# A linear-attention and gated-FFN block on one core: scaled tiles spread over three units, and operands of the next pair prepared in another order

**Trace summary.** How to read it: one execution, slowest core, us unless ns; L and a number is a source line. 1 busy time by engine, 2 the same in 40 slices (tenths; PEclk the granted TensorE clock), 3 DMA queues, 4 the chain that set the end, 5 groups by cost and what they waited for, 6 DMA issues and landing times.

```text
span 828.5 us, 10413 instructions
## 1 busy us (share of the span) xinstructions
PE 776.4 (94%) x3457; PEld 616.3 (74%) x3457; DVE 631.2 (76%) x906; ACT 366.8 (44%) x613; POOL 472.4 (57%) x352
## 2 busy tenths in 40 slices
PE   6898999999998798799999999977999999999996
PEld 3684786886786586678888888856888888888885
DVE  5877573773788748889889778798778778778858
ACT  3646555655655433443544524333344343344321
POOL 4437427627627819736546445779753653652694
PEclk9998999999999999899999999989999999999999
DMA  8864213413742344224233123302421321321032
GB/s 246 175 151 155 101 52 112 155 51 110 204 80 90 96 121 100 37 67 77 52 76 56 41 58 51 115 14 107 97 46 43 65 44 42 67 43 33 0 102 101
DMA packets 199191, 71.16 MB, mean 86 GB/s; under 512 B 174428, under 2 KB 176480, under 8 KB 199144
## 3 DMA queue, kind: packets, MB, share of 16 engines
q1 hardware_dynamic: 182632, 66.39, 31.7%
q10 hardware_dynamic: 16512, 4.19, 2.3%
HBM read 57.94 MB, written 12.60 MB: 85 GB/s over the span
## 4 chain that ended last, share of the span: by engine, by line
PE 74%; DVE 14%; issue 5%; ACT 4%; POOL 2%; DMA 1%; SPq 0%; ACTq 0%; DVEq 0%; POOLq 0%
PE bank L651 23%; PE bank L653 22%; PE bank L652 22%; DVE u L1781 3%; DVE u L1820 2%; DVE stage L1580 1%; PE bank L762 1%; PE bank L784 1%; DVE bx_lo L1555 1%; DVE val L1459 1%; DVE inv L1473 1%; DVE xh L1411 1%; PE bank L785 1%; ACT val L1050 1%; DMA xa<-_attn_hidden_states_dram 1%
## 5 line engine op out<-in xcount | busy, mean ns | idle before, releaser
L651 PE MATMUL bank<-bx_hi,aw_hi 128*128 128x512 f32 x452 | 178.3, 395 | 9.4 <-DVE f_lo L1589 6.7
L653 PE MATMUL bank<-bx_hi,aw_lo 128*128 128x512 f32 x452 | 177.7, 393 | 0.0
L652 PE MATMUL bank<-bx_lo,aw_hi 128*128 128x512 f32 x452 | 177.5, 393 | 0.0
L651 PE MATMUL bank<-f_hi,hd_hi 128*128 128x512 f32 x256 | 101.5, 397 | 8.0 <-DVE g L1848 4.6
L651 PEld LDWEIGHTS bank<-bx_hi,aw_hi 128*128 128x128 f32 x452 | 85.8, 190 | 28.8 <-issue 10.1
L653 PE MATMUL bank<-f_hi,hd_lo 128*128 128x512 f32 x256 | 100.7, 393 | 0.0
L652 PE MATMUL bank<-f_lo,hd_hi 128*128 128x512 f32 x256 | 100.5, 392 | 0.0
L1993 POOL TENSOR_TENSOR aw_lo<-ftr,aw_hi 128x512 fp32r<-128x512 f32 x74 | 99.7, 1362 | 0.1
L652 PEld LDWEIGHTS bank<-bx_lo,aw_hi 128*128 128x128 f32 x452 | 86.0, 190 | 18.4
L653 PEld LDWEIGHTS bank<-bx_hi,aw_lo 128*128 128x128 f32 x452 | 85.6, 189 | 18.4
L1781 DVE TENSOR_TENSOR u<-bank,u 128x512 f32<-128x512 f32 x120 | 80.3, 682 | 17.1 <-PE bank L653 17.1
(11 more groups left out here) (210 smaller groups left out, 1726.0 us busy)
## 6 DMA issues: line engine op xcount, KB each, us to landing
fraw<-in_L_ffn_W_dram SPq DMA_DIRECT2D x448, 32.0 KB, 1.8
f2raw<-w_hadamard_scratch SPq DMA_DIRECT2D x15, 512.0 KB, 3.7
wmx<-in_L_wmod_dram SPq DMA_DIRECT2D x4, 1024.0 KB, 5.8
c_raw<-in_L_ffn_W_dram SPq DMA_DIRECT2D x16, 256.0 KB
xt<-_attn_hidden_states_dram SPq DMA_DIRECT2D x16, 256.0 KB, 2.8
w_hadamard_scratch<-c_out ACTq DMA_DIRECT2D x8, 512.0 KB, 4.5
x_scratch<-xt SPq DMA_DIRECT2D x16, 256.0 KB, 2.1
xp<-x_scratch SPq DMA_DIRECT2D x16, 256.0 KB, 2.7
```

What stands on the lines that cost most here:

```text
L651: nc.tensor.matmul(o, l_hi, r_hi, start=first, stop=False)
L652: nc.tensor.matmul(o, l_hi, r_lo, start=False, stop=False)
L653: return nc.tensor.matmul(o, l_lo, r_hi, start=False, stop=last)
```

**Starting point.**

| what | value |
|---|---|
| time, median of 3 runs | 835.72 us (835.5 to 835.87) |
| the profiled execution's own time | 830.22 us |
| its span | 828.5 us |
| mean granted TensorE clock | 0.981 |
| TensorE matmul busy | 776.4 us (94%) |
| VectorE busy | 631.2 us (76%) |
| GpSimd busy | 472.4 us (57%) |
| ScalarE busy | 366.8 us (44%) |
| chain that ended last | TensorE 74%, VectorE 14%, issue 5%, ScalarE 4%, GpSimd 2% |

**Computes.**

```python
def attention(x, q_w, k_w, v_w, o_w, ...):      # 16 heads of 32
    q, k, v = x @ q_w.T + q_b, x @ k_w.T + k_b, x @ v_w.T + v_b
    qp, kp = elu(q) + 1, elu(k) + 1
    kv = einsum('bhsd,bhse->bhde', kp, v)
    z = einsum('bhsd,bhd->bhs', qp, kp.sum(axis=2))
    return (qp @ kv / (z + 1e-6)) @ o_w.T + o_b

def ffn(x, W1, W2, W3):                         # hidden width 2048
    hidden = silu(x @ W1.T) * (x @ W3.T)
    return fwht(hidden) @ W2.T                  # Walsh-Hadamard over the hidden axis

sa, ca, ga, sb, cb, gb = split(silu(c) @ wmod, 6)
h = layernorm(x) * (1 + ca) + sa
x = x + ga * attention(h)
h = layernorm(x) * (1 + cb) + sb
out = x + gb * ffn(h)
```

**Modification.**

1. Eight tiles of `acc` were scaled in the last unit of a pair; now tiles 4 and 5 are scaled in unit 5 of the pair, 6 and 7 in unit 6, and 0 to 3 in unit 7. From then on tiles 4 to 7 get each partial product as two VectorE steps, `out_ps * gb` in place in PSUM and an addition into `acc`. The loads of `x` for it use the two `xb` buffers in place of four `xp`, so that `ftr` is free for the next transposes.
2. In unit 7 the operands of the next pair move: on VectorE one low part to behind the `u4` sums, one sum behind `c12(0)`, another low part behind `c12(1)`, four steps between the fourth and the fifth evacuation, and one behind the eighth; GpSimd makes its three low parts at the end.
3. In unit 0 the weight transposes for unit 1 move to the front on VectorE, GpSimd makes the weight parts before the W2 part, and sums of operands move up; unit 1 takes one of them over, and makes its own transposes behind `u4`.
4. At the end of attention ScalarE and VectorE handle the inverse before the first weights; low parts 1 and 3 of the last attention output go from GpSimd to VectorE.

The diff, cut to its core:

```diff
         B12 = 12
-        B_ORDER = ((0, 1, B12, 5, 3, 2, 4, 6), (0, 1, 3, 2, 4, 5, 6))
+        B_ORDER = ((0, 1, 3, B12, 5, 4, 2, 6), (0, 1, 3, 2, 4, 5, 6))
         B_DVE = ((0, 1, B12, 5, 3, 2), (0, 1, 3, 2))
...
             return u + 1 if u < NG else u
+        SCALED = {NG - 3: (4, 5), NG - 2: (6, 7), NG - 1: (0, 1, 2, 3)}
+        def scaled_in(u):
+            return SCALED.get(u % NG, ())
+        def scaled_at(u, k):
+            return 2 * TT * (u // NG) + [i for v in sorted(SCALED) for i in SCALED[v]].index(k)
+        def scaled_before(u, k):
+            return any(k in ks for v, ks in SCALED.items() if v <= u % NG)
...
-                n = 2 * TT * (u // NG) + k
-                if k >= 4:
-                    sp.wait_ge(pre_done, n - 3)
+                n = scaled_at(u, k)
+                if n < 2:
+                    sp.wait_ge(xt_full, 2 * TT)
                 else:
-                    sp.wait_ge(a_lo, a_all(prep_of(u)))
+                    sp.wait_ge(pre_done, n - 1)
                 b, t = pair_batch(u, 1 - k // TT), k % TT
-                sp.dma_start(xp[k % 4][:, :], x1_dram[b, t * P:(t + 1) * P, :]).then_inc(ld_xp[k % 4], 16)
+                sp.dma_start(xb[n % 2][:, :], x1_dram[b, t * P:(t + 1) * P, :]).then_inc(ld_xp[n % 2], 16)
             def store_out(u, k):
-                n = TT * (u // NG) + k // 2 + 1
-                if k % 2:
-                    sp.wait_ge(fin_dve, n)
+                p = u // NG
+                if k >= TT:
+                    sp.wait_ge(out_evac, 8 * u + k + 1)
+                elif k % 2:
+                    sp.wait_ge(fin_dve, 2 * p + k // 2 + 1)
                 else:
-                    sp.wait_ge(fin_pool, n)
+                    sp.wait_ge(fin_pool, 2 * p + k // 2 + 1)
                 j, t = 1 - k // TT, k % TT
...
                     load_gb(1)
+                for k in scaled_in(u):
+                    load_x1p(u, k)
                 if u % NG == NG - 1:
-                    for k in range(2 * TT):
-                        load_x1p(u, k)
                     for k in range(2 * TT):
...
                             pe.wait_ge(h0_lo, max(kt, 1))
+                    elif t == 0 and kind == "o" and b == NB - 1:
+                        if kt % 2:
+                            pe.wait_ge(last_lo, kt // 2 + 1)
+                        else:
+                            pe.wait_ge(split_lo, split_at[("a", b, 0)] + kt // 2 + 1)
                     elif t == 0 and kind in ("k", "o"):
...
             normaliser_epsilon(NB - 1)
+            inverse_hi(NB - 1)
+            stage_modulate(0, range(2, KT))
             weight_hi(0, 0)
             weight_hi(0, 1)
-            inverse_hi(NB - 1)
-            stage_modulate(0, range(2, KT))
             operand_hi(0, 0)
-            weight_hi(0, 2)
             inverse_out(NB - 1, 0)
...
                 to_hi(("a", NB - 1, g))
-                if g == 0:
-                    operand_hi(0, 1)
-                if g == 1:
-                    weight_hi(0, 3)
-                if g == 2:
-                    weight2_raw_hi(0)
+            weight2_raw_hi(0)
+            weight_hi(0, 2)
+            weight_hi(0, 3)
+            operand_hi(0, 1)
             weight2_to_hi(0, 0)
...
                         weight2_raw_hi(q)
+                if u == 1:
+                    operand_hi(0, 6)
                 prepare(0, 1, 3, 4)
...
                 silu_0(1)
-                operands(3)
                 silu_1(0)
                 silu_1(1)
-                operands(2)
                 hidden_hi(u, 1, 0)
...
                 prepare(5, 6)
-                operands(4, 5, 6)
+                operands(3, 2, 4, 5, 6)
                 if 1 <= u <= TT:
...
                             stage_modulate(1, range(2 * i, 2 * i + 2))
+                        if n == 0:
+                            for k in (0, 1, 3, 4):
+                                weight_hi(1, k)
                         act.wait_ge(multiplied, n + 1)
                         nc.scalar.activation(hd_hi[j][:, i, :], s1[i][:, :], ACT.Copy).then_inc(hid_hi, 1)
+                        if j == 0 and i == 0:
+                            operand_hi(0, 3)
+                            weight2_raw_hi(1)
+                            weight_hi(1, 2)
                         if j == 0 and i == 1:
                             operand_hi(0, 5)
-                            weight2_raw_hi(1)
-                            weight_hi(1, 0)
-                            weight_hi(1, 1)
                         if j == 1 and i == 0:
-                            operand_hi(0, 3)
-                            weight_hi(1, 3)
-                            weight_hi(1, 4)
-                            weight_hi(1, 2)
+                            operand_hi(0, 4)
                 operand_hi(0, 2)
-                operand_hi(0, 4)
-                operand_hi(0, 6)
                 weight_hi(1, 5)
...
+            def last_attention_lo(g):
+                key = ("a", NB - 1, g)
+                dve.wait_ge(split_hi, split_at[key] + 1)
+                hi, lo = split_tile(key)
+                nc.vector.tensor_tensor(lo, val_tile(key), hi.bitcast(F32), ALU.subtract).then_inc(last_lo, 1)
             def weight_tr(q, which):
...
                     dve.wait_ge(a_lo, a_all(q - 1))
-                if q == NG:
-                    dve.wait_ge(pre_done, 2 * TT)
                 nc.vector.transpose(ftr[which][:, :, :], (fraw if q else fraw_first)[which][:, :, :]).then_inc(f_tr, 1)
...
                     if t == 0 and b == NB - 1:
-                        weight_tr(0, 0)
                         inverse(b)
                         inverse_lo(b)
+                        weight_tr(0, 0)
+                    if t == 3 and b == NB - 1:
                         weight_tr(0, 1)
-                    if t == 3 and b == NB - 1:
-                        operand_lo(0, 0)
                     if t == 1 and b == 0:
...
                 attention(NB - 1, g)
-                if g < 3:
-                    add_residual(dve, NB - 2, g + 1)
-                if g == 2:
-                    operand_lo(0, 1)
+                if g % 2:
+                    last_attention_lo(g)
+            operand_lo(0, 0)
+            for t in range(2, TT):
+                add_residual(dve, NB - 2, t)
             weight2_raw_lo(0)
+            operand_lo(0, 1)
             for t in range(TT):
...
+                for which in range(2):
+                    weight_tr(1, which)
                 hidden(0, 0)
+                operand_sum(0, 3)
                 hidden(0, 1)
...
                 evacuate(0)
-                for which in range(2):
-                    weight_tr(1, which)
-                operand_sum(0, 3)
+                operand_sum(0, 4)
+                operand_lo(0, 3)
                 hidden(1, 0)
-                operand_lo(0, 3)
-                operand_sum(0, 4)
+                operand_sum(0, 2)
                 hidden(1, 1)
-                operand_sum(0, 2)
                 operand_lo(0, 2)
-                operand_sum(0, 6)
                 evacuate(1)
+            steps = [0]
...
                     if u == NG:
-                        dve.wait_ge(fin_pool, TT)
-                        dve.wait_ge(fin_dve, TT)
+                        dve.wait_ge(fin_pool, 2)
+                        dve.wait_ge(fin_dve, 2)
                     dve.wait_ge(copied, 2 * (u - 1) + i + 1)
...
-                def add_final(k):
-                    n = 2 * TT * (u // NG) + k
-                    dve.wait_ge(out_evac, 8 * u + k + 1)
-                    dve.wait_ge(pre_done, n + 1)
-                    tile = acc[:, (1 - k // TT) * TT + k % TT, :]
-                    nc.vector.tensor_tensor(tile, tile, g1[k % 2][:, :], ALU.add).then_inc(fin_dve, 1)
                 def evacuate(k):
                     j, t = 1 - k // TT, k % TT
+                    p = u // NG
                     dve.wait_ge(out_full, 8 * u + k + 1)
...
                         nc.vector.tensor_copy(tile, out_ps[t][:, :]).then_inc(out_evac, 1)
-                    elif u % NG < NG - 1:
+                    elif not scaled_before(u, k):
+                        nc.vector.tensor_tensor(tile, tile, out_ps[t][:, :], ALU.add).then_inc(out_evac, 1)
+                    elif k >= TT:
+                        nc.vector.tensor_tensor(out_ps[t][:, :], out_ps[t][:, :], gb_bc[:, j, :], ALU.mult).then_inc(scale_step, 1)
+                        steps[0] += 1
+                        dve.wait_ge(scale_step, steps[0])
+                        dve.wait_ge(pre_done, scaled_at(u, k) + 1)
                         nc.vector.tensor_tensor(tile, tile, out_ps[t][:, :], ALU.add).then_inc(out_evac, 1)
                     else:
-                        n = TT * (u // NG) + k // 2
-                        if k % 2 == 0 and k >= 2:
-                            dve.wait_ge(fin_pool, n)
-                        if k % 2 and k >= 2:
-                            dve.wait_ge(fin_dve, n)
```

(90 more changed lines are left out.)

**Effect.** Slower: a run takes 1.5% more time than it did.

The changed kernel takes 847.83 us (median of 4 runs, 846.93 to 849.2), the kernel before 835.61 us (834.37 to 835.87) beside it: a ratio of 1.0151, 95% interval 1.0133 to 1.0168. It is slower by 12.2 us.

The account below looks back on a forecast made before the run. TensorE was taken to bound the kernel wherever its rows are full, the change acting elsewhere. Gains of 3, 3 and 8 us make 14; less 5.5 us (scaling 5, tail 0.5), about 8.5 us net: 827 us, range 819 to 835.

Parts of the forecast that it names:

- three joints: End of attention, first unit to second, first pair to second: TensorE idle 22.8 us together, 14 us of it to be gained.
- End of attention: 3 us back: End of attention: two low parts move from GpSimd to VectorE, the reciprocal goes ahead of a transpose; 3 us gained.
- Unit 0: 6 us gained at the handover, 3 us of new standing, 3 left: Unit 0 to 1: earlier transposes, sums, weight parts gain 6 of 7.8 us; ScalarE waiting for GpSimd's sums costs 3.
- The spread scaling: Early-scaled tiles need two VectorE steps per evacuation; TensorE stands about 1.5 us at four unit boundaries, less with two tiles: 5 us.
- Pair change: 8 us: First pair to second: fewer GpSimd scaling steps, five VectorE operand steps moved later, evacuations freed of a GpSimd wait; 8 us gained.
- The tail: 0.5 us: End of the kernel: about 0.5 us longer, two steps per tile in place of one and a half.
- The way to slower that was named: VectorE backlog at four scaled boundaries and steps between evacuations stall TensorE, 14 us; joints give 9: 841 us; chance of slower 0.12.

**Why the prediction was wrong.**

The forecast was 827 us, range 819 to 835, with 0.83 on faster; the time was 847.8. It counted 14 us of gains at three joints, the end of attention, the handover of unit 0 to unit 1 and the change from the first pair of batches to the second, against 5.5 us of costs.

**The main cause: steps moved in in-order queues to places in front of what TensorE waited for.** An engine works through its queue in the order of the program, so a step holds up all that stands behind it. Two groups of steps were moved so, and together they are worth 13.3 us: with both put back in the changed kernel it took 834.5 us in place of 847.8, and the kernel before beside it 834.6. One group is in units 0 and 1. The next unit's weight transposes went ahead of the first hidden tile on VectorE (7.00 us idle for weights that had not landed), and weight parts ahead of the hidden tile's rounding on ScalarE. With the order of these two units alone put back the kernel took 839.6 us, 8.2 us less. The other is a pair of residual additions, moved down from between the last attention tiles to directly in front of the low part of W2, `f2z_lo`, for which TensorE waits (3.6 us, and 0.8 with the additions back). Two stores in the sync queue wait for these additions, and behind the stores stand those very weight loads, which started at 285.6 us in place of 279.4. With the additions alone put back the kernel took 841.1 us, 6.7 us less. The prediction put nothing on these additions.

**"End of attention: 3 us back" was lost to what moved on VectorE.** The prediction followed the low parts that left GpSimd, and did not count the residual additions and an operand's low part, which went behind the attention tiles in the same lines of the diff. The first SiLU of unit 0 came 5.2 us later in the trace (297.96 against 292.79 us). In a kernel with the additions back, and with the early transposes and weight parts set behind the first hidden tiles, it came at 293.37 us, still 0.6 later than before. So the additions explain most of the loss, and no run shows the 3 us.

**"Unit 0: 6 us gained at the handover, 3 us of new standing, 3 left" is the step that failed by most: its cost was mis-sized.** The gain was there. The wait of 6.7 us at the handover was gone, and `f_lo`, the low part of the transformed W2 for which TensorE had stood there, came 8.3 us late (343.67 against 335.41 us) where the Hadamard product of W2 just ahead of it had been 17.5 us late, so about 9 us came back. But TensorE stood 7.7 us in unit 0 (4.6 and 3.1 us), none before from 285 to 320 us, and the mean granted clock was 0.83 from 300 to 330 us, where it had been 1.00. The prediction saw ScalarE's wait for GpSimd's sums only. It never asked when the weights land that the early transposes read, though the issue of those loads takes 16.8 us. It took the transposes to start some 15 us sooner; the first came 12.6 us sooner (297.27 against 309.91 us), the second not before 305.52. And in unit 1 the next transposes, moved behind the `u4` sums, held GpSimd, VectorE and TensorE in turn, a TensorE wait of 6.3 us that it did not name. With the additions back and the hidden tiles let through first, ahead of the transposes and weight parts, the kernel came to a ratio of 1.0008 to the kernel before, 5.3 us less than with the additions back alone, without a wait at the handover and with the 6.3 us in unit 1. Making the steps early was not the error; putting them in front was.

**The spread scaling was seen, priced at 5 us and measured at 8.2.** Scaling all tiles in the last unit of a pair took the changed kernel to 839.62 us. The mechanism was right: two VectorE steps for a scaled tile delay `f_lo`, for which TensorE then stood 1.4 to 2.3 us at four boundaries, 7.2 us in all. Two parts of the size were missed. Where two tiles were scaled the prediction took less than 1.5 us, but there VectorE also waited for GpSimd to scale the tile in the same unit (1.08 and 1.32 us), and TensorE stood 2.3 us. And around the stand the granted clock was lower (0.83 from 510 to 520 us), so the boundary of units 5 and 6 cost 3.9 us and that of 13 and 14 3.5.

**"Pair change: 8 us" came out near 1.** From the Hadamard product of unit 6 to that of unit 8 the kernel before took 74.5 us and the changed one 73.5, a boundary wait of 1.4 us included. The waits that the prediction wanted gone are gone or small (9.3 us in three places became 1.1 and 1.1). In their place TensorE stood 6.2 us at unit 8 for a ScalarE copy: the last operand's sum was put behind eight evacuations, ScalarE waited for it 5.86 us, and the copy stood behind it. The prediction followed VectorE to the end of its backlog, and not the queue of the engine that waits for it. (It counted seven operand steps on VectorE; the diff has eight, and this sum is one.) No run changed this order alone, so this part rests on the trace.

**The tail: 0.5 us** was right within what can be read. From the first scaled evacuation of the last unit to the end of VectorE's work it was 10.65 us before and 10.98 after.

**The way to slower that was named**, four boundaries and the steps between evacuations costing 14 us at 841 us, had 8.2 us of it right (the scaling) and missed the larger part, the 13.3 us around units 0 and 1.

With the additions, the order of units 0 and 1 and the scaling all put back, the rest of the change makes the kernel faster: 827.0 us, ratio 0.9911. That this is the forecast of 827 us is chance: it comes from another kernel. The costs found, 13.3 and 8.2 us, less this gain of 9.2 us, are the 12.2 us that were measured. The trace of the kernel with all three put back shows part of the gain in the units: from unit 8 to unit 14 they take 31.0 us each in place of 31.3. Which remaining piece gives which part of the 0.9% was not separated; only the swap of one low part and one sum acts in these six units, as far as the diff shows. The rest is open, and the two traces cannot settle it, as the profiled execution of before was 5.4 us shorter than its median.

A second reading fits the end of attention, and no run separates it from the first. With the two residual additions put back between the attention tiles they took 0.68 us each (1.16 and 1.17 in the kernel before), and behind them 3.46 us for both, where GpSimd ran two weight parts at 1.9 us each that took 1.3 elsewhere. The Trainium skill, page "SBUF — State Buffer", section "Who interferes with whom", says that a VectorE instruction with two SBUF inputs contends with a GpSimd instruction that reads SBUF, and that the pair of ports that they share is an exclusive lock. The traces agree (0.68 against 1.73 us on average for the same addition), and so a step moved without any wait on it may still take over twice as long.

**What to carry to other kernels.**

Before a step is moved up in an in-order queue, ask for each thing it reads when that lands, and name the step behind it that TensorE waits for; put the early step directly behind that one and not in front (here that was worth 5.3 us). Before a step is moved down, follow what it releases through the other queues, the sync queue above all: here two additions held two stores, and the stores held 32 weight loads. Work moved off a last stage on account of its full engines (the spread scaling) is paid again in each stage that now does the longer form, and there the slack to look at is that between the evacuations and the next thing TensorE reads, not the engine's busy share.

**What the runs showed that was not expected.**

The residual additions were worth 5.1 us even with the old order of unit 0, where VectorE did not wait for the loads. And short stands cost more than their length: TensorE's wait of 2.3 us at the boundary of units 5 and 6 put the next landmark 3.9 us back, with the granted clock at 0.83 there (mean of 510 to 520 us), where the kernel with the additions, the order of units 0 and 1 and the scaling put back ran 480 to 520 us at 1.00 without a stand.

The clock also differs where the program does not. Up to unit 5 that kernel and the one with only the additions and the order of units 0 and 1 put back run the same program (on two chips). From 262 to 280 us their traces show mean granted clocks of 1.00 and 0.81, and the first SiLU of unit 0 comes at 293.98 and 295.68 us. So a difference of one or two microseconds between single traces can be this, and here it is the medians that decide.
